# Moving two start-up waits in a fused retention and mixture-of-experts kernel: GpSimd's wait for the blank slot table and ScalarE's split of the fifth chunk's columns

**Profiler page.** How to read it: one execution, slowest core, us unless ns; L and a number is a source line. 1 busy time by engine, 2 the same in 40 slices (tenths; PEclk the granted TensorE clock), 3 DMA queues, 4 the chain that set the end, 5 groups by cost and what they waited for, 6 DMA issues and landing times.

```text
span 780.6 us, 16924 instructions
## 1 busy us (share of the span) xinstructions
PE 736.6 (94%) x5452; PEld 657.3 (84%) x5452; DVE 534.2 (68%) x1395; ACT 347.1 (44%) x723; POOL 480.5 (62%) x532
## 2 busy tenths in 40 slices
PE   4899999999999999998799999999999999999990
PEld 3788888888888988887689999999999999999980
DVE  7467787887878787788595565756566565564592
ACT  3434444443444444453154444435445254445492
POOL 4467778787877788657665444455443465444765
PEclk9899999999999999999999999999999999999995
DMA  7314432221222222322415242253523435222872
GB/s 229 125 30 89 114 96 69 67 66 52 55 65 67 67 67 61 97 82 69 133 64 163 40 142 49 48 162 49 141 46 91 106 54 155 35 42 44 216 253 93
DMA packets 56307, 72.10 MB, mean 92 GB/s; under 512 B 7870, under 2 KB 47550, under 8 KB 54336
## 3 DMA queue, kind: packets, MB, share of 16 engines
q1 hardware_dynamic: 41760, 53.58, 21.8%
q0 software_dynamic: 14464, 17.87, 13.1%
q10 hardware_dynamic: 32, 0.02, 0.0%
HBM read 49.24 MB, written 22.22 MB: 92 GB/s over the span
## 4 chain that ended last, share of the span: by engine, by line
PE 84%; DVE 4%; issue 3%; ACT 3%; POOL 3%; DMA 2%; SPq 1%; POOLq 0%; ACTq 0%; DVEq 0%
PE ps_h L1406 7%; PE ps_out L1408 7%; PE ps_out L1406 7%; PE ps_out L1407 7%; PE ps_h L1407 7%; PE ps_h L1408 7%; PE ps_o L572 6%; PE ps_mix L548 3%; PE ps_mix L550 3%; PE ps_mix L549 3%; PE ps_mix L689 3%; PE ps_o L578 2%; PE ps_t L605 2%; PE ps_y L548 2%; PE ps_qk L548 2%
## 5 line engine op out<-in xcount | busy, mean ns | idle before, releaser
L1684 POOL DMA_INDIRECT acc_rows<-rows_out,acc_at_u x56 | 91.5, 1634 | 142.3 <-ACT rows_out L1369 129.5
L1342 ACT ACTIVATE hidden<-ps_h,b_all 128x512 f32<-128x512 f32 x128 | 87.5, 685 | 132.9 <-PE ps_h L1408 110.8
L1408 PE MATMUL ps_out<-w_hi,h_lo 128*128 128x256 f32 x512 | 144.2, 282 | 0.0
L1407 PE MATMUL ps_out<-w_lo,h_hi 128*128 128x256 f32 x512 | 144.2, 282 | 0.0
L1406 PE MATMUL ps_out<-w_hi,h_hi 128*128 128x256 f32 x512 | 143.9, 281 | 0.0
L1515 DVE CAST h_hi<-hidden 128x512 fp32r<-128x512 f32 x112 | 50.2, 448 | 112.5 <-ACT hidden L1342 111.9
L1406 PE MATMUL ps_h<-xg_hi,w_hi 128*128 128x512 f32 (+1 forms) x260 | 103.7, 399 | 0.1
L1517 DVE TENSOR_TENSOR h_lo<-hidden,h_hi 128x512 fp32r<-128x512 f32 x128 | 89.5, 699 | 20.4 <-ACT hidden L1342 16.5
L1406 PEld LDWEIGHTS ps_out<-w_hi,h_hi 128*128 128x128 f32 x512 | 96.9, 189 | 5.8 <-DVE h_lo L1517 0.4
L1407 PE MATMUL ps_h<-xg_lo,w_hi 128*128 128x512 f32 (+1 forms) x260 | 101.6, 391 | 0.0
L1407 PEld LDWEIGHTS ps_out<-w_lo,h_hi 128*128 128x128 f32 x512 | 96.8, 189 | 5.2
(11 more groups left out here) (215 smaller groups left out, 1722.8 us busy)
## 6 DMA issues: line engine op xcount, KB each, us to landing
landing<-in_w1T SPq DMA_DIRECT2D x7, 1024.0 KB
landing<-in_w SPq DMA_DIRECT2D x7, 1024.0 KB
xt_raw<-in_xT SPq DMA_DIRECT2D x32, 128.0 KB, 5.0
x_tok<-in_xk SPq DMA_DIRECT2D x32, 128.0 KB, 2.2
x_again<-in_xT SPq DMA_DIRECT2D x32, 128.0 KB, 5.0
x_rows<-x SPq DMA_DIRECT2D x32, 128.0 KB
acc_rows<-x SPq DMA_DIRECT2D x32, 128.0 KB, 1.8
acc_all<-acc_rows SPq DMA_DIRECT2D x8, 512.0 KB, 8.6
```

The source lines that it names most:

```text
L1342: act.activation(hidden[:, k % 2, :], ps_h[k % 2][:, :], ACT.Relu, bias=bias).then_inc(s["relu_done"], 1)
L1407: pe.matmul(out_, a_hi, b_lo, start=False, stop=False, skip_group_check=True)
L1408: return pe.matmul(out_, a_lo, b_hi, start=False, stop=last, skip_group_check=True)
L1684: pool.indirect_dma_start(acc_rows, bass.IndirectOffsetOnAxis(ap=acc_at_u[:, par, m:m + 1], axis=0), rows_out[:, par, m, :], None, compute ...
```

**Timings so far.**

| what | value |
|---|---|
| time, median of 3 | 782.46 us (780.79 to 782.70) |
| the profiled execution: time | 782.37 us |
| the profiled execution: span | 780.6 us |
| TensorE busy | 736.6 us, 94% |
| VectorE, ScalarE, GpSimd busy | 534.2, 347.1, 480.5 us |
| mean granted TensorE clock | 0.985 |
| the longest chain: TensorE's share | 84% |

**Reference program.**

```python
x = layernorm(x + attn(x))
x = layernorm(x + ffn(x))

def attn(x):                                  # 8 heads, 32 wide for q and k, 64 for v
    q, k, v = split(x @ w_qkv.T)
    q, k = xpos(q, k)
    r = einsum('bhtd,bhsd->bhts', q, k) * scale * decay_mask
    o = einsum('bhts,bhsv->bhtv', r, v)
    return silu(x @ w_gated.T) * normalise_heads(o) @ w_proj.T

def ffn(x):                                   # 4096 tokens, E = 8, K = 2, 1024 slots an expert
    topv, topi = top_k(softmax(x @ gate_w.T), 2)
    slot = topi * cap + rank_within_expert    # tokens over the capacity are dropped
    h = relu(dispatched @ fc1_w.T + fc1_b)
    return sum over 2 of gates * (h @ fc2_w + fc2_b)[slot]
```

**Modification.** Two moves in the first steps; no arithmetic, buffer or transfer is changed. In ScalarE's stream the split of the columns of chunk 4 (`Chunk(1, 0)`, the fifth) leaves the end of the first step and comes behind `proj_out(1)` in the second. In GpSimd's stream the wait for the two writes of the blank table leaves the first step and comes ahead of the first scatter, that of chunk 0 in the fifth step.

```diff
@@ scalar, step(b, c)
                     if isinstance(m.n, int) and m.n == 1:
                         proj_out(1)
+                        split_x(Chunk(1, 0))
...
                 m = Chunk(b + 1, c)
-                if m.live and Chunk(b, c).live:
+                if m.live and Chunk(b, c).live and not (isinstance(m.n, int) and m.n == NC):
                     split_x(m)
@@ gpsimd, step(b, c)
                 if isinstance(m0.n, int) and m0.n == 0:
                     split_weights(3)
                     pool.wait_ge(s["zero_set"], 4)
-                    pool.wait_ge(s["ids_set"], 16 * TOPK)
                 if Chunk(b, c, 4).live:
+                    if isinstance(b, int) and Chunk(b, c, 4).n == 0:
+                        pool.wait_ge(s["ids_set"], 16 * TOPK)
                     scatter_ids(Chunk(b, c, 4))
```

**Effect.** The kernel needs nearly the same time, 0.36% less.

The kernel after takes 779.0 us (median of six, 777.23 to 779.50) against 781.89 us before (median of six taken beside it). The ratio is 0.9964, with a 95% interval of 0.9952 to 0.9976: 2.8 us faster, between 1.9 and 3.8.

The account below looks back on a forecast made before the run. The prediction took TensorE (94% busy) to bound the kernel. It summed 1.9 us from earlier gate products and 2.7 us from the clock to 4.6 us, 782.5 to 777.9 us, range 776.2 to 780.5.

Parts of the forecast that it names:

- That time won at the start reaches the end almost whole: Whole kernel: TensorE is 94% busy with tiny waits after the first chunks, so start-up gains should reach the end.
- That two engines stood in waits for data that their next work doesn't read: First steps: GpSimd waits 2.53 us for the blank table, ScalarE 4.78 us for the fifth chunk's columns; both waits go.
- That the gate products start 1.9 us earlier: First steps: the gate copy ends near 28.5 rather than 30.34, so the gate products start about 1.9 us earlier.
- That the clock's fall cost 3.4 us and that 2.7 of them would come back: First steps: 6.8 us at 1.2 GHz lost about 3.4 us; 2.7 taken as won back.
- with only about 1.1 us of standing it should mostly stay at 2.4 GHz: First steps: with TensorE's standing cut to about 1.1 us, the clock should mostly not fall.
- the two terms: First steps: gate products starting about 1.9 us earlier, plus 2.7 us from the clock; sum 4.6 us.
- The term of 2.7: First steps, clock: 2.7 of 3.4 us won, as the mean of staying up (likelier) and a shorter fall.
- its likelier case: First steps: the clock stays up at 2.4 GHz, held likelier than a shorter fall.
- That the standing is the cause of the fall: First steps: TensorE stood from 27.9 to 30.39, and the granted clock then fell to 0.50 for 6.8 us.

**Why the prediction was right in its direction, and where its size was off.**

The change made the kernel 2.9 us faster by the medians (781.89 to 779.0; ratio 0.9964, 0.9952 to 0.9976), where 4.6 us were forecast. The main cause: ScalarE no longer waits in its queue for the fifth chunk's columns ahead of the copies that TensorE needs. With that move alone the kernel took 779.29 us against 781.71; with GpSimd's move alone it took 781.75. In the profiled executions the gain has two parts. The gate products, the sixteen matmuls of 8 columns that wait for ScalarE's gate copy, start 1.6 us earlier, counted from the first chunk's product with v. The work behind them takes 1.6 to 2.0 us less, because TensorE's clock was down for 3.4 us instead of 6.8.

**That time won at the start reaches the end almost whole.** Right for the change: the second chunk's product with v comes 3.2 us nearer to the first one, and the end of the span 2.9. It isn't so for every gain there: where the standing of the kernel before was filled with ten dense matmuls and no wait was moved, 2.8 us were won up to that product and 1.4 were left at the first of the experts' 120 transposes, in the one trace.

**That two engines stood in waits for data that their next work doesn't read.** Right for both, but only ScalarE's wait was on the path. The gate products wait for ScalarE's gate copy. With GpSimd's wait gone and ScalarE's kept, the q/k sum started at 23.10 instead of 25.92 us, and TensorE stood for 2.48 us as before (2.47). With ScalarE's gone, GpSimd's sum becomes the next thing in line: its move takes the way to the gate products from 6.83 to 6.38 us. That 0.45 us is smaller than what the medians can tell apart (779.29 and 779.0).

**That the gate products start 1.9 us earlier.** Nearly. From the first product with v it is 6.38 us instead of 8.00, so 1.6. Most of the missing 0.3 lies in the end of the value projection, behind which ScalarE's copies start: the prediction has it at about 26.9 us, but in the trace before its last matmul starts at 26.71 and lasts 0.39, to 27.10. In the kernel after, the copy of v began 0.04 us behind that end (26.74 to 26.78). The 8.00 itself varies: 7.63 and 7.50 us were measured with GpSimd's move alone and with five filler matmuls in the kernel before, which both kept ScalarE's wait.

**That the clock's fall cost 3.4 us and that 2.7 of them would come back.** Here the step failed: "with only about 1.1 us of standing it should mostly stay at 2.4 GHz". It didn't stay there in any trace with such a standing at this place. TensorE stood for 1.23 us in both traces of the kernel after, for 1.18 us with ScalarE's move alone, and for 1.21 us with five filler matmuls in the kernel before; the clock fell to 1.2 GHz in all four. The price was nearly right: with the standing filled by ten dense matmuls in the kernel before, the clock stayed at 1.00 and the work from the gate products to the next product with v took 4.78 us instead of 7.88, 3.1 us. The part that came back was not: in the kernel after that work took 6.31 and 5.89 us, so 1.6 and 2.0 us came back, by a fall of 3.4 us instead of 6.8. In the first trace the two terms give 1.6 + 1.6 = 3.2 us up to the second product with v, of which 2.9 are left at the end. The term of 2.7 was a mean of staying up and of a shorter fall, so that the forecast stayed within reach of the result although its likelier case never came.

**That the standing is the cause of the fall.** Supported: with it filled, the clock stayed up in the first steps, in the kernel before (one trace, 2.5 us won by the ratio) and in the kernel after (one trace). There five dense matmuls took the 1.2 us, and the time was 777.03 us, 1.6 us lower again by the ratios to the kernel before and 2.0 by the medians; the sixteen thin products behind it were still there. But the standing doesn't set the fall's length: 1.2 us in the kernel before brought the same 6.8 us fall as 2.5 us did. The Trainium skill, "TensorE: Matmul & The Clock Gate", section "HAM oscillation — how this bites in real kernels", warns of idle gaps longer than any here; by it the clock would have stayed up in every kernel here, and the traces disagree with it: the clock fell behind a standing of 1.2 us with thin products after it.

**What stays open** is why the fall was short in both traces of the kernel after and long in the other four that had one in the first steps. The change need not be the reason. At the turn from attention to the experts all eight traces have the same standing, 1.08 to 1.10 us, ahead of eight matmuls of 64 columns; there the clock stayed up in four, fell for 3.4 us in two and for 6.8 us in two, and the two traces of the kernel after differ (no fall, and 6.8 us). So the length at one place changes by execution, and two short falls of two can be chance. The moment changes too: in the first steps the fall began at 29.4 to 31.0 us in five of the traces and at 32.4 in the second of the kernel after. In all six it ended only after the next chunk's dense projections had begun; these begin at 32.6 and 32.3 us in the two traces of the kernel after and at 34.5 to 36.2 in the other four. That fits a fall which lasts until dense work comes, but two traces can't show it. Nor is it known how often each length comes in the executions without a trace: with ScalarE's move alone they took 777.39 to 781.24 us, and the profiled one, with the long fall, was the slowest. The mean granted clock of the kernel before went from 0.977 to 0.988 over 26 executions, so the time at half clock differs by execution there too. The Trainium skill, "TensorE: Matmul & The Clock Gate", section "What's actually happening", says that the monitor runs free of the kernel's start, so that the moment of a change varies between runs; the two traces of the kernel after agree with that, as the fall began 2.1 and 3.5 us behind the start of the gate products.

**What to carry to other kernels.**

A wait at the head of an in-order queue delays everything behind it, so place it by its first reader; but of two such waits only the one that the critical engine's next operand passes through is worth time, and the other may be worth nothing alone (here 2.4 us against none). Price a standing of TensorE twice, by its length and by the granted clock behind it: here the clock was the larger part, 3.1 us for a standing of 2.5. The half clock costs that only where the chain goes through TensorE: at the turn to the experts 6.8 us of it cost 0.2, by the two traces of the kernel after. Where the standing can't be removed, a few dense matmuls of no use in it may do as much as the wait's removal: ten of them won 2.5 us in the kernel before, and five won a further 1.6 to 2.0 us in the kernel after. And take a second trace before a fall of the clock is put down to a change: two traces of the same kernel differed in when and whether it came.

**What the runs showed of the hardware.**

- In the first steps the granted clock fell to 0.50 after a standing of only 1.2 us that was followed by sixteen matmuls of 8 columns, in four traces of four; with the standing filled by dense matmuls it stayed at 1.00 (one trace of each kernel).
- A standing alone doesn't decide it. At the turn to the experts, 1.08 to 1.10 us ahead of eight matmuls of 64 columns, the clock fell in four traces of eight, 2.1 to 3.9 us behind the end of the standing.
- The ten falls ahead of TensorE's last matmul lasted 3.4 us (four) or 6.8 us (six), with nothing in between, and in the first steps a standing of 1.2 us could bring the long one as well as one of 2.5 us.
- Two traces of the same kernel, with the same standing at the same place (6.38 us behind the first product with v in both), had the fall 2.1 us and 3.5 us behind the start of the gate products.
